# Graph attention: leaky ReLU on ScalarE into PSUM, the ELU regrouped, one power and one negation a batch, feature copy ahead of the exponentials

### What does this kernel compute?

```python
# x: (16, 512, 128) f32, adj: (16, 512, 512) int32
xn = layernorm(x)                                  # per node, over 128
h = xn @ W                                         # 128 x 128
e = (h @ a_src)[:, :, None] + (h @ a_dst)[:, None, :]
e = where(e > 0, e, 0.2 * e)                       # leaky ReLU
e = where(adj > 0, e, -9e15)
x = x + elu(softmax(e) @ h)
x = x + ffn(layernorm(x), ...)                     # second phase
```

### What was edited?

Five things. The leaky ReLU moves from VectorE into ScalarE's addition (`Prelu` in place of `Identity`), which now writes to PSUM, into the two banks of `b_h`, so two tiles are in flight, and the score reads them there. The ELU is regrouped: `min(exp(y), 1) - 1` and `max(y, 0) + x` on VectorE, one sum on GpSimd, where there were two. Both norms' variances go through one addition and one power. The four negations of a batch become one behind the last score, so all exponentials come behind it. Of the four copies of transposed probabilities ScalarE keeps two and VectorE has two (before: three and one); the copy of the next normalized features (`xnT`) and its transposes on TensorE go ahead of the exponentials and of the gather.

```diff
 GpSimd
-            def power(x, out, var_sem, out_sem, bt):
-                wait(pool, var_sem, bt.num + 1)
-                nc.gpsimd.tensor_tensor(out[:], x[:], k["neg_half"][:, 0:T], ALU.pow).then_inc(out_sem, 1)
+            def power(bt, a, c):
+                pool.wait_ge(S["var"], bt.num + 1)
+                nc.gpsimd.tensor_tensor(both(rstd, a, c), both(var_eps, a, c),
+                                        k["neg_half"][:, 0:T * (a + c)].rearrange("p (k t) -> p k t", t=T),
+                                        ALU.pow).then_inc(S["rstd"], 1)
...
-                    pool.wait_ge(S["ymax"], r.num + 1)
-                    pool.wait_ge(S["yexp"], r.num + 1)
-                    nc.gpsimd.tensor_tensor(y[:], y[:], yexp[:], ALU.add).then_inc(S["ysum"], 1)
-                    pool.wait_ge(S["ysum"], r.num + 1)
+                    pool.wait_ge(S["ylow"], r.num + 1)
+                    pool.wait_ge(S["yhigh"], r.num + 1)
                     x1 = k["x1_all"][:, r.num].rearrange("p (t f) -> p t f", t=T)
-                    nc.gpsimd.tensor_tensor(x1, y[:], x1, ALU.add).then_inc(S["x1"], 1)
+                    nc.gpsimd.tensor_tensor(x1, y[:], yexp[:], ALU.add).then_inc(S["x1"], 1)
 VectorE
-            def leak(s, i):
-                dve.wait_ge(S["z"], s.num * T + i + 1)
-                nc.vector.scalar_tensor_tensor(out=z[:, i], in0=z[:, i], scalar=ALPHA, in1=z[:, i],
-                                               op0=ALU.mult, op1=ALU.max).then_inc(S["leak"], 1)
             def score(s, i):
-                dve.wait_ge(S["leak"], s.num * T + i + 1)
+                dve.wait_ge(S["z"], s.num * T + i + 1)
...
-                nc.vector.tensor_tensor_reduce(out=e[:, i], in0=z[:, i], in1=masked[:, i], scale=1.0,
+                nc.vector.tensor_tensor_reduce(out=e[:, i], in0=leaked(i), in1=masked[:, i], scale=1.0,
...
-            def negate(s, i):
-                dve.wait_ge(S["score"], s.num * T + i + 1)
-                nc.vector.tensor_scalar(neg_max[:, i:i + 1], row_max[:, i:i + 1], -1.0, None,
-                                        ALU.mult).then_inc(S["nmax"], 1)
+            def negate(s):
+                dve.wait_ge(S["score"], (s.num + 1) * T)
+                nc.vector.tensor_scalar(neg_max[:], row_max[:], -1.0, None, ALU.mult).then_inc(S["nmax"], 1)
...
                 if s.real():
-                    leak(s, 0)
+                    score(s, 0)
+                    score(s, 1)
+                if g.real():
+                    turn_copy(g, 2)
                 if r.real():
-                    dve.wait_ge(S["yscaled"], r.num + 1)
-                    nc.vector.tensor_scalar(ymin[:], y[:], 0.0, None, ALU.min).then_inc(S["aggr"], 1)
-                    dve.wait_ge(S["aggr"], r.num + 1)
-                    nc.vector.tensor_scalar(y[:], y[:], 0.0, -1.0, ALU.max, ALU.add).then_inc(S["ymax"], 1)
+                    dve.wait_ge(S["yexp"], r.num + 1)
+                    nc.vector.tensor_scalar(yexp[:], yexp[:], 1.0, -1.0, ALU.min, ALU.add).then_inc(S["ylow"], 1)
+                    nc.vector.scalar_tensor_tensor(out=y[:], in0=y[:], scalar=0.0, in1=tiles(r),
+                                                   op0=ALU.max, op1=ALU.add).then_inc(S["yhigh"], 1)
                 if s.real():
-                    score(s, 0)
-                if s.real():
-                    leak(s, 1)
-                    negate(s, 0)
-                    score(s, 1)
-                    leak(s, 2)
-                    negate(s, 1)
                     score(s, 2)
                 if g.real():
                     turn_copy(g, 3)
                 if s.real():
-                    leak(s, 3)
-                    negate(s, 2)
                     score(s, 3)
-                if s.real():
-                    negate(s, 3)
+                    negate(s)
 ScalarE
+    def leaked(i):
+        return b_h[:, 2 * (i % 2):2 * (i % 2) + 2].rearrange("p a c -> p (a c)")
             def add_src(s, i):
-                wait(act, S["score"], (s.num - 1) * T + i + 1)
-                nc.scalar.activation(z[:, i], b_ed[:], ACT.Identity, bias=hs[:, s.par, i, F:F + 1]).then_inc(S["z"], 1)
+                if i >= 2:
+                    act.wait_ge(S["score"], s.num * T + i - 1)
+                nc.scalar.activation(leaked(i), b_ed[:], ACT.Prelu, bias=hs[:, s.par, i, F:F + 1],
+                                     alpha=ALPHA).then_inc(S["z"], 1)
...
-                    for i in range(T - 1):
-                        add_src(s, i)
+                    add_src(s, 0)
+                    add_src(s, 1)
                 if g.real():
                     turn_copy(g, 0)
-                if s.real():
-                    add_src(s, T - 1)
+                if r.real():
+                    act.wait_ge(S["yscaled"], r.num + 1)
+                    wait(act, S["x1"], r.num)
+                    nc.scalar.activation(yexp[:], y[:], ACT.Exp).then_inc(S["yexp"], 1)
                 if g.real():
                     turn_copy(g, 1)
-                    turn_copy(g, 2)
-                if r.real():
-                    act.wait_ge(S["aggr"], r.num + 1)
-                    wait(act, S["ysum"], r.num)
-                    nc.scalar.activation(yexp[:], ymin[:], ACT.Exp).then_inc(S["yexp"], 1)
+                if s.real():
+                    add_src(s, 2)
+                    add_src(s, 3)
+                if a.real():
+                    act.wait_ge(S["xT"], a.num + 1)
+                    wait(act, S["ed"], a.num)
+                    nc.scalar.activation(xnT[:], b_xT[:], ACT.Copy).then_inc(S["xnT"], 1)
...
                     wait(act, S["rinv"], s.num - 1)
+                    act.wait_ge(S["nmax"], s.num + 1)
                     for i in range(T):
-                        act.wait_ge(S["nmax"], s.num * T + i + 1)
                         nc.scalar.activation(prob[:, s.par, i], e[:, i], ACT.Exp, bias=neg_max[:, i:i + 1],
...
 TensorE (the transposes of the next features move ahead of turn_prob(g, 2))
                     turn_prob(g, 1)
-                    turn_prob(g, 2)
-                    gather(g, 0)
-                    turn_prob(g, 3)
...
                 if a.real() and not a.first():
                     pe.wait_ge(S["xn"], a.num + 1)
...
                     turn(b_xT, xn[:].rearrange("p t f -> p (t f)")).then_inc(S["xT"], 1)
+                if g.real():
+                    turn_prob(g, 2)
+                    gather(g, 0)
+                    turn_prob(g, 3)
```

More of the change, by code:

```diff
@@ L157, in phase_gnn @@
     stats = sb("stats", [P, T, 6])
-    mv = sb("mv", [P, T, 2])
-    var_eps = sb("var_eps", [P, T])
-    rstd = sb("rstd", [P, T])
+    moments = sb("moments", [P, 2, T, 2])
+    var_eps = sb("var_eps", [P, 2, T])
+    rstd = sb("rstd", [P, 2, T])
     xn = sb("xn", [P, T, F])
@@ L164, in phase_gnn @@
     masked = sb("masked", [P, T, N])
-    z = sb("z", [P, T, N])
     e = sb("e", [P, T, N])
@@ L174, in phase_gnn @@
     y = sb("y", [P, T, F])
-    ymin = sb("ymin", [P, T, F])
     yexp = sb("yexp", [P, T, F])
     stats2 = sb("stats2", [P, T, 6])
-    mv2 = sb("mv2", [P, T, 2])
-    var_eps2 = sb("var_eps2", [P, T])
-    rstd2 = sb("rstd2", [P, T])
     xn2 = sb("xn2", [P, T, F])
@@ L209, in phase_gnn, with both @@
     S = {n: sem("g_" + n) for n in (
-        "stat", "var", "rstd", "xc", "xn", "xT", "xnT", "h", "ed", "hs", "z", "mask", "leak", "score", "nmax",
-        "prob", "pT", "probT_a", "probT_v", "hp", "hpT", "hn", "rinv", "yscaled", "aggr", "yexp", "ymax", "ysum", "x1",
-        "stat2", "var2", "rstd2", "xc2", "xn2", "x2T", "xn2T", "sx", "sxkeep")}
+        "stat", "var", "rstd", "xc", "xn", "xT", "xnT", "h", "ed", "hs", "z", "mask", "score", "nmax",
+        "prob", "pT", "probT_a", "probT_v", "hp", "hpT", "hn", "rinv", "yscaled", "yexp", "ylow", "yhigh", "x1",
+        "stat2", "xc2", "xn2", "x2T", "xn2T", "sx", "sxkeep")}
+    COPIES = T // 2
+    def leaked(i):
+        return b_h[:, 2 * (i % 2):2 * (i % 2) + 2].rearrange("p a c -> p (a c)")
+    def both(tile, a, c):
+        return tile[:, 0 if a else 1:2 if c else 1]
     FIRST, LAST = 0, B + 5
@@ L270, in _ @@
                 nc.gpsimd.memset(k["ones_n"][:, n, n:n + 1], 1.0).then_inc(p_const, 1)
-            def power(x, out, var_sem, out_sem, bt):
-                wait(pool, var_sem, bt.num + 1)
-                nc.gpsimd.tensor_tensor(out[:], x[:], k["neg_half"][:, 0:T], ALU.pow).then_inc(out_sem, 1)
-            def norm_apply(bt, m, rs, out, rstd_sem, chain_sem, out_sem):
+            def power(bt, a, c):
[3 more added lines that the diff above has]
+                                        ALU.pow).then_inc(S["rstd"], 1)
@@ L277, in norm_apply @@
+            def norm_apply(bt, it, slot, out, chain_sem, out_sem):
                 x = k["x1_all"][:, bt.num].rearrange("p (t f) -> p t f", t=T)
-                nc.gpsimd.tensor_tensor(out[:], x, bcast(m[:, :, 0], 2, F), ALU.subtract).then_inc(chain_sem, 1)
-                pool.wait_ge(rstd_sem, bt.num + 1)
```

(83 more changed lines are left out.)

### Where does the old version spend its time?

The page is one execution under the profiler, slowest core; times in us unless marked ns, Lnnn a source line. Parts: engine busy times, 40 slices in busy tenths (PEclk is TensorE's granted clock), DMA queues, the critical chain, the costliest instruction groups (busy, mean ns, idle before and its releaser), DMA issues.

```text
span 1399.5 us, 22422 instructions
## 1 busy us (share of the span) xinstructions
PE 1183.4 (85%) x7590; PEld 620.3 (44%) x7590; DVE 1059.5 (76%) x2713; ACT 661.2 (47%) x1265; POOL 731.4 (52%) x643
## 2 busy tenths in 40 slices
PE   2767666753998999999999999999999999999952
PEld 2444434421444444444445454454545454444421
DVE  5788998842676877878787788878787787878732
ACT  2666665630444544545454554545454454545421
POOL 3566666550223554546556555654655454655753
PEclk9988888875799999999999999999999999999975
DMA  4322222006665637364655646455563736465000
GB/s 135 113 76 76 76 75 68 1 15 90 92 93 76 85 62 106 63 85 73 92 88 79 99 70 85 72 80 87 91 84 63 107 62 85 70 94 76 10 8 7
DMA packets 76833, 103.94 MB, mean 74 GB/s; under 512 B 8496, under 2 KB 35536, under 8 KB 76720
## 3 DMA queue, kind: packets, MB, share of 16 engines
q1 hardware_dynamic: 76720, 102.51, 44.1%
HBM read 21.36 MB, written 4.19 MB: 18 GB/s over the span
## 4 chain that ended last, share of the span: by engine, by line
PE 50%; DMA 10%; DVE 8%; issue 4%; ACT 2%; POOL 2%; SPq 2%; ACTq 0%; POOLq 0%; DVEq 0%
PE b_p L1167 12%; PE b_out L1204 8%; PE b_sum L1217 7%; PE b_p L1184 7%; DMA QS<-q 5%; DMA QS<-mrow 4%; PE b_tail L1301 3%; PE b_p L1187 3%; PE b_tail L1155 2%; PE b_p L1172 2%; DVE b_p L880 1%; DVE fx L966 1%; DVE minus_max L894 1%; PE b_tail L1275 1%; PE b_tail L1278 1%
## 5 line engine op out<-in xcount | busy, mean ns | idle before, releaser
L880 DVE CUSTOM_DVE_ANT_0 b_p<-b_p,causal 128x512 f32<-128x512 f32 (+1 forms) x512 | 317.3, 633 | 99.6 <-PE b_p L1167 98.0
L830 POOL TENSOR_TENSOR s_prob<-s_prob,s_prob_j 128x512 f32<-128x512 f32 x192 | 255.1, 1350 | 262.4 <-PE b_out L1204 257.0
L1167 PE MATMUL b_p<-KS,QS 96*128 96x512 f32 (+3 forms) x1024 | 339.3, 389 | 15.5 <-DVE s_row_max L880 8.6
L1145 ACT ACTIVATE s_prob_j<-b_p 128x512 f32<-128x512 f32 x384 | 223.3, 596 | 191.5 <-PE b_p L1184 136.8
L1184 PE MATMUL b_p<-QS,KS 98*128 98x512 f32 x640 | 284.9, 446 | 11.6 <-DMA QS<-mrow 10.7
L1167 PEld LDWEIGHTS b_p<-KS,QS 96*128 96x128 f32 x1024 | 176.7, 195 | 243.6 <-DVE s_row_max L880 100.3
L1145 ACT ACTIVATE s_prob<-b_p 128x512 f32<-128x512 f32 x256 | 152.7, 597 | 243.2 <-PE b_p L1184 169.9
L885 DVE TENSOR_REDUCE s_row_max<-b_p 128x2 f32<-128x512 f32 (+1 forms) x192 | 132.4, 690 | 67.7 <-PE b_p L1172 66.9
L1184 PEld LDWEIGHTS b_p<-QS,KS 98*128 98x128 f32 x640 | 127.0, 199 | 28.0 <-issue 14.8
L544 PE MATMUL b_hp<-probT,hs 128*128 128x512 f32 x128 | 75.9, 702 | 65.4 <-DVE probT L350 65.4
L1204 PE MATMUL b_out<-s_prob_j,V 128*32 128x384 f32 (+2 forms) x1536 | 124.6, 397 | 4.1 <-ACT s_prob_j L1145 4.0
(11 more groups left out here) (161 smaller groups left out, 1995.3 us busy)
## 6 DMA issues: line engine op xcount, KB each, us to landing
QS<-q SPq DMA_DIRECT2D x192, 256.0 KB, 6.1
adj<-in_adj SPq DMA_DIRECT2D x16, 1024.0 KB, 5.4
KS<-s SPq DMA_DIRECT2D x48, 256.0 KB, 5.6
live<-live SPq DMA_DIRECT2D x64, 128.0 KB, 9.4
x_all<-in_x SPq DMA_DIRECT2D x16, 256.0 KB, 5.7
sxT<-sxT_all SPq DMA_DIRECT2D x16, 256.0 KB, 5.8
out<-fo SPq DMA_DIRECT2D x16, 256.0 KB, 5.8
QS<-mrow SPq DMA_DIRECT2D x64, 16.0 KB
```

Of the source, the lines that this page charges most:

```text
L830: nc.gpsimd.tensor_tensor(to, to, prob_j[:, v - T], ALU.add).then_inc(S["added"], 1)
L880: nc.vector.tensor_tensor_reduce(out=src, in0=src, in1=k["causal"][:, N - width:N], scale=1.0, scalar=-3e38, op0=ALU.add, op1=ALU.max, acc ...
L1145: nc.scalar.activation(prob(h, v).rearrange("p e q -> p (e q)"), b_p2[:, v % 2], ACT.Exp, scale=SCALE).then_inc(S["p2_exp"], 1)
L1167: ins = nc.tensor.matmul(bank[:, i], QS[0:KROWS, h.n, e, P * tile:P * tile + P], KS[0:KROWS, h.bt.par, h.n, 0:width], start=(i == 0), stop ...
```

### What were the times without the change?

| what | us |
|---|---|
| median of 3 runs (1394.0 to 1402.49) | 1397.75 |
| the profiled execution, its time | 1401.32 |
| its span in the trace | 1399.5 |
| busy in the span: TensorE / VectorE / ScalarE / GpSimd | 1183.4 / 1059.5 / 661.2 / 731.4 |
| busy from 49 to 270 us (221 us, steady loop of phase one): TensorE / VectorE / ScalarE / GpSimd | 149.05 / 199.72 / 131.80 / 136.33 |

### Faster or slower?

The kernel now needs 5.0% less time.

The changed kernel takes 1329.58 us (median of 4 runs, 1325.01 to 1333.65), the kernel before, beside it, 1399.58 us: a ratio of 0.9503, 95% interval 0.9458 to 0.9549, or 70.0 us less.

What follows compares the result with a forecast made beforehand. VectorE was taken to bound the graph-attention loop: a batch falls 17.5 - 5.7 + 1.4 = 13.2 us, 4.3 us less. With 13.5 full gains, 58 us, the forecast was 1340 us, range 1324 to 1362.

Steps and rivals of the forecast that it cites:

- VectorE sets the pace of the loop: Graph-attention loop: one batch takes 17.48 us, and VectorE's only idle time in it is 1.5 us, for the transposed features.
- The leaky ReLU takes 4.2 us a batch off VectorE: Graph-attention loop: four leaky ReLUs of 1.05 us each leave VectorE, 4.2 us a batch.
- Scores shrink from 1.14 to about 0.69 us: Scores on VectorE: reading one operand from PSUM, with less GpSimd work, brings all four near 0.69 us, 1.8 us less.
- The ELU's two operations are a wash: ELU on VectorE: it keeps two vector operations, so no time was counted as gained or lost.
- Idle time grows from 1.5 to about 2.9 us: VectorE's wait in a batch: four exponentials in a row delay the aggregated features, so it grows by 1.4 us.
- 13.5 full gains of 4.3 us: Sixteen batches pass the scores, the first and last gaining less; counted as 13.5 full gains, 58 us.
- The other side: ScalarE: leaky ReLU shares no table with the exponential; four loads a batch cost 82 us, time near 1422; slower 0.05.

### Why was the prediction right, and which of its steps were off?

The main cause of the outcome is the leaky ReLU, which VectorE did in four instructions of 1.05 us a batch and which now costs nothing on ScalarE. With that alone done, on the kernel before, the time fell from 1400.1 to 1336.5 us; with the other parts and the leaky ReLU left on VectorE (which leaves the scores without an operand in PSUM) it only fell to 1391.7 us. The whole change came to 1329.6 us, inside the forecast range of 1324 to 1362 and 10 us under the point of 1340.

Step by step:

- *VectorE sets the pace of the loop.* Right. It was busy 15.85 of a batch's 17.48 us, and with the leaky ReLU put back it is full again, 15.39 of 16.93 us. In the changed kernel it no longer is, 9.32 of 12.32 us.
- *The leaky ReLU takes 4.2 us a batch off VectorE.* Right, and ScalarE pays nothing: its addition takes 692 ns with it and 691 without, both with the result in SBUF, and 670 ns with the result in PSUM.
- *Scores shrink from 1.14 to about 0.69 us, since one operand comes from PSUM.* Right: 683 ns. With the same instructions but the operand in SBUF they took 1191 ns, and the kernel 1342.0 us; it is the place of the operand, and not what GpSimd has less to do, that makes them short. The Trainium skill, "SBUF — State Buffer", section "Who interferes with whom", says that a VectorE instruction with two SBUF inputs contends with a GpSimd instruction that reads SBUF, and one with at most one such input outside the two-port modes does not; the 1191 and 683 ns agree.
- *The ELU's two operations are a wash.* This term was mis-sized. Two operations stayed two, but they took 1.26 and 1.15 us before, while GpSimd applied the norm, and 0.61 and 0.68 us after, when GpSimd is at the end of its last multiplication and then waits for them: 1.1 us less a batch. VectorE's work fell by 6.53 us in all, where I had 5.7; the 0.8 us in between are within these 1.1, and over 14 batches they come to 11.6 us, about the 10 us that the point lacked.
- *Idle time grows from 1.5 to about 2.9 us.* This step failed in its mechanism: the size agreed, 1.63 to 3.00 us, but by luck, as the wait was not the one I named. I expected VectorE to wait longer for the aggregated features, behind four exponentials in a row. That wait fell from 1.5 to 0.66 us, as TensorE has made the products of the next features during the exponentials. With their copy and transposes at the old place, and all else changed, that wait was 4.25 us in the batch looked at and the kernel took 1354.8 us. The new wait, 1.95 us, is for the third of the four blocks of transposed probabilities, which TensorE makes behind transposes that wait for GpSimd's norm.
- *13.5 full gains of 4.3 us.* The start of the second phase moved by 72.5 us, which is 14 batches at the measured 5.16 us. The count was close; the gain of one batch was too small, by the ELU above all.
- *The other side: a table load at each change between the leaky ReLU and the exponential, 1422 us.* It did not happen. The trace after has one load of 1.283 us in the phase, as the trace before. The Trainium skill, "ScalarE: Activation LUTs", section "Table sets: the hidden batching unit", says that cheap functions such as relu, copy and identity lie in every table set; the single load shows that the leaky ReLU shares the exponential's table as well.

### What carries over to other kernels?

Look for the engine that is full in the stage and ask which of its operations another engine can take into an instruction that it issues anyway: four leaky ReLUs folded into ScalarE's biased addition brought 63.7 of the 70 us. Then price the rest of that engine's instructions by what runs beside them, as an operation that moves to another moment, or reads one operand from PSUM, changes its duration by a factor of 1.7 to 2.9 here: a score took 1191 or 683 ns, the ELU's first operation 1.26 or 0.43 us. Once the full engine is relieved, the chain between engines takes over, and the order of copies counts: 25 us in this kernel, with all other parts of the change in place. But price an order together with what it mends. With the old order, and nothing changed but the leaky ReLU, the kernel took 1336.5 us, so most of those 25 us seem only to win back what other parts had cost.

### What was not expected?

- TensorE's granted clock in the loop (49 to 200 us) rose from 0.81 to 0.98 with the leaky ReLU alone, with no change in TensorE's program. Before, it stood idle some 5 us a batch until VectorE had copied the last block of transposed probabilities, and the two products after that took 2.08 us, at a granted clock of 0.50 (1.2 GHz). With the leaky ReLU alone moved, such a gap is 1.27 us and the products take 1.12 us, at 1.00 (2.4 GHz); in the changed kernel it is 0.17 us, and they take 1.13 us.
- One power of eight columns took 2.58 us on GpSimd and the two powers of four columns 3.07 us: joining them saved 0.5 us, not one of the two.
- With the leaky ReLU alone moved, GpSimd became the limit: its work of 11.05 us and its wait of 1.58 us make up nearly all of a batch of 13.00 us. In the whole change it is busy 7.94 of 12.32 us. So one sum fewer and a single power on GpSimd should be worth more behind the leaky ReLU's move than ahead of it; no run took them alone.
